# One order of a head for three engines, replaced by an order for each, with finer waits in front of the weighing

## The diff under test

`head_order()` goes, and each engine gets a written list of its own: `tensor_order()`, `vector_order()` and `scalar_order()`. The joined entries are split, so that "low", "low values" and "high" are entries themselves and stand elsewhere than before. Weighing of chunk 0 stays behind the last values, but "turn outputs" no longer follows it at once on TensorE, and many operations stand in another place relative to their neighbours. The first half of a weighing waits pair by pair for the low halves of the weights, and in chunk 0 also tile by tile for the values. VectorE gets two waits on its own earlier instructions in `values`. The instructions themselves and their number stay the same.

```diff
--- before.py
+++ after.py
@@ -408,64 +408,73 @@
         def p_block(j, u):
             return p32[:, (KU * j + u) % 2, :].rearrange("p (t s c) -> p t s c", t=2, s=CH)
 
-        def head_order():
-            def sc(j, *pairs):
-                return [(what, j, u) for u in pairs for what in ("scores", "weights")]
-            def out_(j, *numbers):
-                return [("output", j, n) for n in numbers]
-            def values(*tiles):
-                return [("values", 0, t) for t in tiles]
-            def rough(t):
-                return [("rough", 0, t)]
-            def weigh(j):
-                return [("weigh", j, a) for a in range(CH)] + [("normalise", j, 0)]
-            def max_(j):
-                return [("turn maxima", j, 0)]
-            def split(c):
-                return [("split", 0, KD + c)]
-            def split_next(*chunks):
-                return [("split", 0, c) for c in chunks]
-            def turn_out(j):
-                return [("turn outputs", j, 0)]
-            order = []
-            for t in range(NT + 1):
-                order.append(("project", 0, t))
-                if t % 2 == 0 and t < NT:
-                    order += values(t // 2)
-                if 2 <= t < NT:
-                    order.append(("turn", 0, t - 2))
-            order += values(5) + [("turn", 0, NT - 2)] + out_(3, 0) + [("turn", 0, NT - 1)] + out_(3, 1)
-            order += rough(0) + out_(3, 2) + rough(1) + out_(3, 3) + max_(0) + out_(4, 0)
-            order += sc(0, 0, 1) + rough(2) + out_(4, 1) + sc(0, 2, 3) + out_(4, 2) + rough(3) + sc(0, 4) + out_(4, 3)
-            order += split(0) + max_(1) + values(6)
-            order += sc(1, 0, 1) + split(1) + rough(4) + values(7) + sc(1, 2, 3) + split(2) + rough(5) + values(8) + max_(2) + sc(1, 4) + split(3)
-            order += values(9) + [("scores", 2, 0), ("scores", 2, 1)] + rough(6) + weigh(0)
-            order += [("weights", 2, 0)]
-            order += turn_out(0) + [("weights", 2, 1)] + rough(7) + sc(2, 2) + split_next(0) + weigh(1) + sc(2, 3) + out_(0, 0)
-            order += sc(2, 4) + split_next(1) + out_(0, 1) + max_(3) + turn_out(1) + out_(0, 2) + split_next(2) + out_(0, 3)
-            order += sc(3, 0, 1) + out_(1, 0) + split_next(3) + rough(8) + sc(3, 2, 3) + weigh(2) + out_(1, 1) + rough(9) + sc(3, 4)
-            order += split_next(4) + out_(1, 2) + max_(4) + turn_out(2) + split_next(5) + out_(1, 3)
-            order += sc(4, 0, 1) + split_next(6) + out_(2, 0) + sc(4, 2, 3) + weigh(3) + sc(4, 4) + split_next(7) + out_(2, 1)
-            order += turn_out(3) + out_(2, 2)
-            order += weigh(4) + out_(2, 3) + turn_out(4)
-            return order
+        def tensor_order():
+
+            return [
+                ("project", 0, 0), ("values", 0, 0), ("project", 0, 1), ("values", 0, 1), ("project", 0, 2), ("turn", 0, 0),
+                ("values", 0, 2), ("project", 0, 3), ("values", 0, 3), ("project", 0, 4), ("project", 0, 5), ("turn", 0, 1),
+                ("values", 0, 4), ("turn", 0, 2), ("project", 0, 6), ("turn", 0, 3), ("project", 0, 7), ("output", 3, 0),
+                ("turn", 0, 4), ("turn", 0, 5), ("project", 0, 8), ("values", 0, 5), ("turn", 0, 6), ("project", 0, 9),
+                ("turn", 0, 7), ("turn", 0, 8), ("output", 3, 1), ("turn", 0, 9), ("output", 3, 2), ("rough", 0, 0),
+                ("output", 3, 3), ("rough", 0, 1), ("output", 4, 0), ("turn maxima", 0, 0), ("output", 4, 1),
+                ("scores", 0, 0), ("scores", 0, 1), ("rough", 0, 2), ("output", 4, 2), ("scores", 0, 2), ("rough", 0, 3),
+                ("scores", 0, 3), ("output", 4, 3), ("scores", 0, 4), ("turn maxima", 1, 0), ("values", 0, 6),
+                ("scores", 1, 0), ("scores", 1, 1), ("rough", 0, 4), ("values", 0, 7), ("scores", 1, 2), ("rough", 0, 5),
+                ("scores", 1, 3), ("values", 0, 8), ("turn maxima", 2, 0), ("values", 0, 9), ("scores", 1, 4),
+                ("scores", 2, 0), ("rough", 0, 6), ("weigh", 0, 0), ("weigh", 0, 1), ("scores", 2, 1), ("rough", 0, 7),
+                ("turn outputs", 0, 0), ("scores", 2, 2), ("scores", 2, 3), ("weigh", 1, 0), ("weigh", 1, 1),
+                ("output", 0, 0), ("turn outputs", 1, 0), ("output", 0, 1), ("turn maxima", 3, 0), ("scores", 2, 4),
+                ("output", 0, 2), ("scores", 3, 0), ("rough", 0, 8), ("output", 0, 3), ("scores", 3, 1), ("scores", 3, 2),
+                ("weigh", 2, 0), ("weigh", 2, 1), ("scores", 3, 3), ("rough", 0, 9), ("output", 1, 0), ("turn maxima", 4, 0),
+                ("scores", 3, 4), ("output", 1, 1), ("turn outputs", 2, 0), ("scores", 4, 0), ("output", 1, 2),
+                ("scores", 4, 1), ("output", 1, 3), ("scores", 4, 2), ("weigh", 3, 0), ("weigh", 3, 1), ("output", 2, 0),
+                ("scores", 4, 3), ("scores", 4, 4), ("output", 2, 1), ("turn outputs", 3, 0), ("output", 2, 2),
+                ("weigh", 4, 0), ("weigh", 4, 1), ("output", 2, 3), ("turn outputs", 4, 0)]
+
+        def vector_order():
+
+            return [
+                ("values", 0, 0), ("project", 0, 0), ("low", 0, 0), ("project", 0, 1), ("low values", 0, 0), ("low", 0, 1),
+                ("project", 0, 2), ("values", 0, 1), ("project", 0, 3), ("low", 0, 2), ("low values", 0, 1), ("turn", 0, 0),
+                ("values", 0, 2), ("values", 0, 3), ("low", 0, 3), ("project", 0, 4), ("turn", 0, 1), ("low values", 0, 2),
+                ("turn", 0, 2), ("low", 0, 4), ("project", 0, 5), ("project", 0, 6), ("turn", 0, 3), ("low", 0, 5),
+                ("low values", 0, 3), ("values", 0, 4), ("output", 3, 0), ("low", 0, 6), ("project", 0, 7), ("turn", 0, 4),
+                ("project", 0, 8), ("turn", 0, 5), ("turn", 0, 6), ("low", 0, 7), ("low", 0, 8), ("project", 0, 9),
+                ("turn", 0, 7), ("turn", 0, 8), ("low", 0, 9), ("output", 3, 1), ("values", 0, 5), ("turn", 0, 9),
+                ("low values", 0, 4), ("output", 3, 2), ("rough", 0, 0), ("output", 3, 3), ("rough", 0, 1), ("output", 4, 0),
+                ("output", 4, 1), ("weights", 0, 0), ("rough", 0, 2), ("output", 4, 2), ("weights", 0, 1), ("weights", 0, 2),
+                ("rough", 0, 3), ("output", 4, 3), ("weights", 0, 3), ("rough", 0, 4), ("weights", 0, 4), ("weights", 1, 0),
+                ("low values", 0, 5), ("values", 0, 6), ("values", 0, 7), ("weights", 1, 1), ("low values", 0, 6),
+                ("rough", 0, 5), ("weights", 1, 2), ("low values", 0, 7), ("weights", 1, 3), ("values", 0, 8),
+                ("low values", 0, 8), ("values", 0, 9), ("weights", 1, 4), ("low values", 0, 9), ("rough", 0, 6),
+                ("normalise", 0, 0), ("turn outputs", 0, 0), ("normalise", 1, 0), ("weights", 2, 0), ("weights", 2, 1),
+                ("rough", 0, 7), ("weights", 2, 2), ("output", 0, 0), ("weights", 2, 3), ("output", 0, 1),
+                ("turn outputs", 1, 0), ("output", 0, 2), ("weights", 2, 4), ("rough", 0, 8), ("weights", 3, 0),
+                ("weights", 3, 1), ("output", 0, 3), ("rough", 0, 9), ("weights", 3, 2), ("normalise", 2, 0),
+                ("output", 1, 0), ("weights", 3, 3), ("output", 1, 1), ("turn outputs", 2, 0), ("weights", 3, 4),
+                ("weights", 4, 0), ("output", 1, 2), ("output", 1, 3), ("weights", 4, 1), ("normalise", 3, 0),
+                ("output", 2, 0), ("weights", 4, 2), ("weights", 4, 3), ("weights", 4, 4), ("output", 2, 1),
+                ("turn outputs", 3, 0), ("output", 2, 2), ("normalise", 4, 0), ("output", 2, 3), ("turn outputs", 4, 0)]
+
+        def scalar_order():
+
+            return [
+                ("project", 0, 0), ("high", 0, 0), ("project", 0, 1), ("values", 0, 0), ("high", 0, 1), ("project", 0, 2),
+                ("values", 0, 1), ("project", 0, 3), ("turn", 0, 0), ("high", 0, 2), ("turn", 0, 1), ("high", 0, 3),
+                ("project", 0, 4), ("turn", 0, 2), ("high", 0, 4), ("project", 0, 5), ("values", 0, 2), ("values", 0, 3),
+                ("high", 0, 5), ("project", 0, 6), ("turn", 0, 3), ("project", 0, 7), ("high", 0, 6), ("turn", 0, 4),
+                ("high", 0, 7), ("project", 0, 8), ("turn", 0, 5), ("turn", 0, 6), ("values", 0, 4), ("high", 0, 8),
+                ("project", 0, 9), ("high", 0, 9), ("turn", 0, 7), ("turn", 0, 8), ("turn", 0, 9), ("turn maxima", 0, 0),
+                ("weights", 0, 0), ("weights", 0, 1), ("values", 0, 5), ("weights", 0, 2), ("weights", 0, 3),
+                ("turn maxima", 1, 0), ("weights", 0, 4), ("split", 0, 8), ("weights", 1, 0), ("split", 0, 9),
+                ("weights", 1, 1), ("split", 0, 10), ("values", 0, 6), ("weights", 1, 2), ("split", 0, 11),
+                ("turn maxima", 2, 0), ("weights", 1, 3), ("values", 0, 7), ("values", 0, 8), ("weights", 1, 4),
+                ("values", 0, 9), ("weights", 2, 0), ("weights", 2, 1), ("turn outputs", 0, 0), ("weights", 2, 2),
+                ("split", 0, 0), ("weights", 2, 3), ("turn maxima", 3, 0), ("split", 0, 1), ("turn outputs", 1, 0),
```

(44 more changed lines are left out.)

## The computation

```python
def _gate(x, Wsel):
    s = jax.nn.sigmoid(jnp.einsum('bsd,hed->bhse', x, Wsel))
    _, idx = jax.lax.top_k(s, K)                      # K = 2 of E = 8
    mask = jax.nn.one_hot(idx, E, dtype=s.dtype).sum(-2)
    return s * mask

def _moe_attn(x, Wq, Wk, Wv, Wo, Wsel_v, Wsel_o):     # H = 16, P = 64, D = 1024, 1250 tokens
    q = _rope(jnp.einsum('bsd,hdp->bhsp', x, Wq))
    k = _rope(jnp.einsum('bsd,hdp->bhsp', x, Wk))
    gv = _gate(x, Wsel_v)
    v = jnp.einsum('bsd,bhse,hedp->bhsp', x, gv, Wv)
    att = jax.nn.softmax(jnp.einsum('bhsp,bhtp->bhst', q, k) / np.sqrt(P), axis=-1)
    o = jnp.einsum('bhst,bhtp->bhsp', att, v)
    go = _gate(x, Wsel_o)
    return jnp.einsum('bhsp,bhse,hepd->bsd', o, go, Wo)
```

## The kernel as it stood

| | before |
|---|---|
| median of three runs | 3139.75 us |
| profiled execution: time, span | 3141.18 us, 3139.4 us |
| TensorE busy | 2882.3 us, 92% of the span |
| VectorE busy | 1947.5 us, 62% |
| ScalarE busy | 1307.8 us, 42% |
| chain that ended last, by engine | PE 70%, DVE 13%, ACT 8%, issue 5% |
| granted TensorE clock from 550 to 2975 us | 1.00 |

### Profiler output for the unedited kernel

One profiled execution on the slowest core, in us unless ns is written; L12 is line 12 of the kernel. 1 busy time (PEld: TensorE's weight loads), 2 busy tenths in 40 slices (PEclk: granted clock), 3 DMA queues, 4 the chain that ended last, 5 costly groups with the idle time before them and its releaser, 6 DMA issues.

```text
span 3139.4 us, 54815 instructions
## 1 busy us (share of the span) xinstructions
PE 2882.3 (92%) x20307; PEld 1637.7 (52%) x20307; DVE 1947.5 (62%) x4489; ACT 1307.8 (42%) x2611; POOL 470.8 (15%) x336
## 2 busy tenths in 40 slices
PE   2777886999999999999999999999999999999988
PEld 1444444555555565656565655555555555555544
DVE  7666576565656566565656565656565656565775
ACT  1222443353534444444435353535262626262453
POOL 6000103111111111111101010102020202020330
PEclk9988998999999999999999999999999999999999
DMA  3221225220202121212111111111121212020344
GB/s 106 66 70 57 59 74 122 51 76 22 73 25 70 29 66 33 62 36 59 44 51 48 47 53 43 52 43 52 43 63 32 68 28 71 24 75 20 89 97 118
DMA packets 94393, 181.76 MB, mean 58 GB/s; under 512 B 8451, under 2 KB 56119, under 8 KB 94013
## 3 DMA queue, kind: packets, MB, share of 16 engines
q1 hardware_dynamic: 46170, 120.90, 12.8%
q10 hardware_dynamic: 43794, 41.93, 5.7%
q0 software_dynamic: 4176, 15.49, 2.4%
HBM read 161.00 MB, written 22.40 MB: 58 GB/s over the span
## 4 chain that ended last, share of the span: by engine, by line
PE 70%; DVE 13%; ACT 8%; issue 5%; DVEq 2%; ACTq 1%; DMA 1%; POOL 0%; SPq 0%; POOLq 0%
PE ps L1686 24%; PE ps L1718 21%; PE ps L1703 7%; PE ps L1781 3%; ACT pT L1400 3%; ACT p L1398 2%; PE ps L1766 2%; PE ps L1858 2%; PE ps L1747 2%; DVE v L1072 2%; PE ps L1767 2%; PE ps L1557 1%; DVEq L559 1%; PE ps L1836 1%; DVE h_hi L883 1%
## 5 line engine op out<-in xcount | busy, mean ns | idle before, releaser
L1686 PE MATMUL ps<-wo_hi,og_hi 128*128 128x512 f16 x1312 | 497.7, 379 | 3.0 <-DVE arena L1106 1.5
L1686 PE MATMUL ps<-wo_hi,og_lo 128*128 128x512 f16 x1312 | 497.1, 379 | 0.0
L1686 PE MATMUL ps<-wo_lo,og_hi 128*128 128x512 f16 x1312 | 497.1, 379 | 0.0
L1718 PE MATMUL ps<-wqkv_hi,xT_hi 128*128 128x512 f16 x1280 | 485.8, 379 | 0.0
L1718 PE MATMUL ps<-wqkv_lo,xT_hi 128*128 128x512 f16 x1280 | 485.6, 379 | 0.0
L1718 PE MATMUL ps<-wqkv_hi,xT_lo 128*128 128x512 f16 x1280 | 485.5, 379 | 0.0
L1100 DVE TENSOR_TENSOR pT<-p,pT 125x500 f16<-125x500 f32 x400 | 278.7, 697 | 223.6 <-ACT pT L1400 223.6
L1070 DVE TENSOR_TENSOR vprod<-ps,gv 125x512 f32<-125x512 f32 x160 | 110.3, 690 | 415.1 <-PE ps L1718 415.1
L753 POOL TENSOR_TENSOR wo_lo<-stage,wo_hi 128x1024 f16<-128x1024 f32 x64 | 136.4, 2130 | 1536.2 <-ACT stage L1433 1536.2
L1398 ACT ACTIVATE p<-ps,consts 125x500 f32<-125x500 f32 x400 | 269.7, 674 | 231.7 <-PE ps L1767 176.7
L1382 ACT ACTIVATE vt<-v 125x64 f16<-125x64 f32 x160 | 41.1, 257 | 716.7 <-DVE v L1072 716.7
(11 more groups left out here) (272 smaller groups left out, 5204.0 us busy)
## 6 DMA issues: line engine op xcount, KB each, us to landing
stage<-wqkv SPq DMA_DIRECT2D x128, 320.0 KB, 3.0
go_b<-goT_dram ACTq DMA_DIRECT2D x160, 250.0 KB, 4.5
stage<-wo SPq DMA_DIRECT2D x64, 512.0 KB, 3.9
xb<-x SPq DMA_DIRECT2D x20, 448.0 KB
a_dram<-h_hi SPq DMA_DIRECT2D x10, 560.0 KB
h_lo<-a_dram SPq DMA_DIRECT2D x10, 560.0 KB
x_dram<-xb SPq DMA_DIRECT2D x10, 500.0 KB
x_dram<-rowvecs POOLq DMA_DIRECT2D x10, 500.0 KB, 21.7
```

The costliest lines, as they stand in the source:

```text
L1686: last = pe.matmul(ps[:, 6 + half, :], o_part_[:, j % 2, k, a, :], w_part[:, k, half * HALF:(half + 1) * HALF], start=(k == 0 and o_part_ ...
L1718: last = pe.matmul(ps[:, values_bank(i), :], x_part[:, k, i, :], w_part[:, k, 2 * P:WQKV], start=(k == 0 and x_part is xT_hi and w_part is ...
```

## A guess before measuring

TensorE was taken to bound the heads, with 4.7 us idle a head; a gain of 2.3 us times 16, or 37 us, cut to 34 us for unforeseen waiting, gave 3105 us, range 3080 to 3133 us.

## On the chip

Faster: a run takes 1.5% less time than it did.

The changed kernel takes 3090.23 us, the median of four runs (3088.26 to 3092.91); beside it the kernel before took 3138.74 us. The ratio is 0.9845, with a 95% interval from 0.9828 to 0.9862: 48.5 us less.

The account below looks back on a forecast made before the run.

Parts of the forecast that it names:

- its idle time, about 4.7 us a head and 75 us in all: TensorE in the 16 heads: idle 73.9 of 2425.0 us at full clock, all the change can win.
- the scores would no longer wait for the exponentials: Scores on TensorE: spread out between outputs, against a wait of 1.3 us a head on the exponentials before.
- the last tile of values would still come some 0.6 us late: Weighing of chunk 0: VectorE has low weights of pair (1, 4), 0.69 us, before the last values' low half.
- 2.3 us of idle time a head: TensorE in each head: about 2.3 us of 4.7 left after the waits that stay or come.
- The turned outputs were to wait 0.8 us: Chunk 0 on TensorE: maxima of rough tile 6, 1.19 us and two short steps, stand ahead of normalising on VectorE.
- The second weighing was to wait 0.5 us for the gating: Second weighing on TensorE: still follows VectorE's gating closely, some 0.5 us.
- Turns 8 and 9: Turns in each head: may cost 0.3 us.
- the rough tile that it counted ahead of the turned outputs: Chunk 0 on TensorE: turned outputs come behind a scores pair and a rough tile, about 1 us of other work.
- The way to the other side: In-order VectorE carries late-fed operations ahead of urgent ones: three new stalls, about 1.5 us a head, 3172 us; slower 0.08.
- Turns 5 and 6: VectorE's order: the example of late-fed operations ahead of urgent ones, here low 7 and 8; no size of its own.

## Afterwards

### Why the prediction was right, and where its sizes were off

**The main cause.** TensorE sets the pace of the 16 heads, and the change took away its waits: over the heads its idle time fell from 73.9 to 25.9 us with the same matmuls, and the kernel from 3138.74 to 3090.23 us. About half of it lies in one place of each head, between the weighings of chunks 0 and 1, where TensorE's waits fell from 32.0 to 8.4 us over the execution. The way from one to the other goes over VectorE's normalising, the turned outputs and VectorE's gating and takes about 3.4 us, before and after. Before, TensorE had too little to do there; now it has two more pairs of scores, and ScalarE makes the exponentials of pair (2, 1) ahead of the gated outputs. With just these three entries put back, the changed kernel took 3121.33 us, 31 us more. About 9 us of that are a new wait of 0.57 us a head that the kernel before did not have in this form, so some 22 us hang on the three entries themselves, most of them waits behind the first weighing. The rest of the gain comes from the other places in the orders and from the finer waits; no run divides it further by place.

**The steps that held.** The prediction said that TensorE bounds the heads and that its idle time, about 4.7 us a head and 75 us in all, is all there is to win. The measured difference is that idle time's: 48.0 of the 50.0 us between the profiled spans. It said that the scores would no longer wait for the exponentials as before: these waits were 1.3 us in the head that it read and are 0.2 us now. It said that the last tile of values would still come some 0.6 us late: the trace after has 0.42 us in the same head, and 7.9 us in all 16. The sign and the range of 3080 to 3133 us held.

**The term that was mis-sized.** It left 2.3 us of idle time a head and came to a gain of 34 us and 3105 us; 25.9 us over 16 heads are 1.6 us a head, and the gain is 48.5 us. (4.7 less 2.3 is 2.4 us and not the 2.3 that it went on with, a slip of 1.6 us in all.) Three of its terms were too large. The turned outputs were to wait 0.8 us, since VectorE takes the maxima of rough tile 6 first; they wait 0.33 us, because the maxima hold the normalising up by 0.36 us only: it begins at 1378.66 us, 0.40 us after the first weighing ends, instead of 0.04. The second weighing was to wait 0.5 us for the gating and shows no wait in that head: the low weights of pair (2, 0) no longer stand ahead of the gating, and scores (2, 3), which the prediction did not name, fill the time. Turns 8 and 9 were to cost 0.3 us and cost nothing: TensorE's transposes of queries and keys have no wait in the whole trace. The prediction also took each wait as a price of its own, and there its mechanism was incomplete: the waits on the normalising and on the gating are one chain, as the run with a single operation moved shows below. That its time still came within 15 us of the measured one is in part luck: the rough tile that it counted ahead of the turned outputs was in that chain before and gives nothing by itself, and of the two pairs of scores that were brought into it, it counted one.

**The orders and the finer waits.** The prediction did not part them. With the new orders and the old waits the kernel took 3102.06 us, 36.9 us less than before; with the old order and the finer waits 3128.53 us, 10.4 us less. In the head read of the changed kernel 18 of the 40 matmuls of the first weighing run before the last tile of values is there, and without the finer waits the wait for it is 22.0 us in all instead of 7.9.

**The way to the other side.** It was that VectorE, in strict order, carries late-fed operations ahead of urgent ones. Turns 5 and 6, which the prediction named, did no harm that shows as a wait of TensorE. But the mechanism is real: with TensorE's new order as one list for all three engines the kernel took 3423.99 us, 285 us more than before. TensorE then waited 140 us for row maxima (83.4 ahead of the rough tiles, 56.7 ahead of the turned maxima) that VectorE had behind low weights, and it was busy for 103.8 us longer with the same matmuls, at a granted clock of 0.95 in the heads instead of 1.00. With VectorE's gating and second normalising alone moved ahead in that list it was still 3395.2 us. So TensorE's places gain nothing when the engines that feed it merely follow its list. The Trainium skill, "TensorE: Matmul & The Clock Gate", section "Architectural detail: the array is 16× 32×32, not 1× 128×128", calls the queues of ScalarE and VectorE strict FIFO. By that rule an operation at the head whose input is late holds up all behind it, and the traces agree: 140 us of waits on row maxima behind unready low weights. What was not tried is a single list with TensorE's new order and other places for the operations of VectorE and ScalarE, so it is open how near one list could come, and also which of the two engines needs its own order more.

**Why one moved operation gives nothing.** In the kernel before, the turned outputs moved behind a rough tile on TensorE alone left 3139.26 us against 3139.62 (ratio 0.9999, 0.9989 to 1.0009). Their wait fell from 1.23 to 0.70 us, and the next one, on the gating, rose from 0.76 to 1.29. The two weighings stayed 5.3 us apart. Both waits belong to one chain of latencies, and moving work about inside it left their sum as it was; work brought into it from outside lowers it, as the two pairs of scores do in the changed kernel (0.52 us instead of 1.99). The chain itself can be shortened too: with the three entries put back it took 3.0 us instead of 3.4, because VectorE had the maxima done as the weighing ended.

### What to carry to other kernels

When the pacing engine waits several times within a few microseconds, look for a round trip over the other engines that these waits share; measure it from end to end and bring work into it from outside, rather than reorder what the pacing engine already does in it. With a new order for the pacing engine, give the engines that feed it theirs, and look there for operations whose input is late ahead of ones that are waited for. A finer wait is worth what can run before the last input and what follows can use: 12 us here on top of good orders, 10 us alone.

### What the runs showed of the hardware

After waits near each other TensorE lost its clock in some heads. With the finer waits alone it waited 1.59 and 0.38 us with 1.4 us of work between them, and then the granted clock was 0.50 for about 3 us, and 40 matmuls took 3.23 us instead of 1.92. That happened in six of 16 heads, though the turned outputs waited 1.58 or 1.59 us in all 16. The kernel before, with 3.8 us of waits in the same place of each head, lost its clock once, and the changed kernel, with 0.9 us there, not at all. What decides between these heads the traces do not show. Such a fall cost less than the longer matmuls suggest, 0.1 to 0.9 us a head and 2.9 us in all six, as the slow matmuls took the place of a wait of 0.80 us behind them.

The granted clock was 1.00 or 0.50 in stretches that hold one level alone, which are 2.4 and 1.2 GHz. The Trainium skill, "TensorE: Matmul & The Clock Gate", Part 1, names these two states, and the traces agree.

VectorE's busy time rose from 1947.5 to 2010.6 us with the same 4489 instructions. Part of it is instructions that take longer beside one of GpSimd's, where the new orders put them. The timeline of the changed kernel:

```profile
1416.62 1.40 POOL L755 TENSOR_TENSOR wqkv_lo<-stage,wqkv_hi 128x640 f16<-128x640 f32 x1 [2.27 <-ACT stage L1432]
1416.73 2.42 DVE L1114 TENSOR_TENSOR pT<-p,pT 125x500 f16<-125x500 f32 x2
```

Two low weights took 2.42 us beside GpSimd's subtraction and 1.26 us at 1384.66 us, where GpSimd did nothing; the difference of 1.16 us is near the 1.29 us for which the two lie together. The mean of these instructions rose from 697 to 766 ns, and their busy time by 21.5 us. A sharper case is a low half of a tile of values, 0.21 us in other places: at 1359.95 us it took 2.16 us and ended at 1362.11, just behind a GpSimd subtraction that ran from 1359.46 to 1362.02. The busy time of these low halves rose from 38.4 to 69.8 us. The Trainium skill, "Trainium Architecture — The Big Picture", section "What this means for kernel authors", calls the port pair that VectorE and GpSimd share an exclusive lock and not a split of bandwidth; both cases are near what that would give, as the VectorE instruction ends later by about the time for which the two lie together. Since VectorE is not the bound, the 63 us cost little here; no run took the collision away.
